# The scan moved into the FFN's layer norm, the searches ahead of the convolution, unread matmuls regrouped

## The chip, the cores and the metric

The kernel runs on one core of one Trainium2 chip. The metric is the device time of one execution in microseconds (us), as the median of repeated runs. Its engines are called PE (TensorE, the matrix unit), DVE (VectorE), ACT (ScalarE), POOL (GpSimd) and SP (SyncE, which issues most DMAs). They run side by side and wait for each other by semaphores.

## What is computed

A small language model tower over 8 sequences of 1024 tokens, 64 features wide: an embedding, an attention, an FFN with 8 experts of which one is taken, a state-space block and an FFN with 64 experts of which two are taken. Weight and bias set-up is left out here.

```python
h = tanh(concat(emb1[x // 128], emb2[x % 128]) @ W.T + b)
h = h + attention(layernorm(h))              # softmax(x x^T / 8) x, per sequence
h = h + ffn8(layernorm(h))                   # gelu, gate of 8, the best expert's output times its probability
# state-space block
xc = silu(layernorm(h) @ w1.T + b1)          # 64 -> 128 channels
y  = silu(batchnorm(conv1d(xc, 5 taps, per channel) + bd))
for t in range(1024):                        # the scan: per channel and state
    s  = exp(A) * s + y[t] * Bm
    ys[t] = sum(s * Cm) + Dv * y[t]
h = h + ys @ w2.T + b2
h = h + ffn64(layernorm(h))                  # router logits, top 2 of 64 experts, softmax gates
```

## The kernel before

The 8 sequences are the units of the tower. For each, tokens lie on 128 partitions in 8 tiles of 64 features. The work is a software pipeline written out by hand: `unit(q)` of each engine holds the attention and the 8-expert FFN of unit q (`front`), the state-space block and the router of unit q-1 (`back`, called `prev`), and the embedding and first layer norm of unit q+1 (`pre`). The order in which each engine's `unit` calls its steps is the order in which the engine runs them; every engine works through its own queue strictly in that order. After the tower (about 680 us) come the routing of tokens to the 64 experts, a loop over expert blocks, and a gather of the results.

A layer norm on DVE is made of `deviations` (sum, centred rows, squares, variance; L1077 to L1083), the root of the variance, `scaled` (L1109) and `split` (L1113, L1114), which writes the rows as two float16 parts for PE to transpose. The root is either nine small DVE instructions, or, in the five units of `ROOT_UNITS = range(2, LAST)`, that is 2 to 6, a power on GpSimd (L504). In these units `layernorm` takes a function `meanwhile`, which DVE runs between asking for the root and waiting for it.

The steps around the change, on DVE:

- `top_values` and `top_indices` find the two best experts of each token of unit q-2, from its router logits (`lg`, which lie in `up`). `top_indices` is called "the searches" here: eight MAX_INDEX and two copies (L1253 to L1256).
- `convolution(prev)` waits for ACT's first SiLU (L604), and its product goes to ACT's second SiLU (`silu2`, L610).
- `context(q)` waits for PE (L789) and adds the attention to h (L1142 to L1146).
- `scan(prev)` (L1214) reads the second SiLU and writes `gst`; PE waits for it.
- `one_hot` (L1261) prepares the embedding of unit q+1; SyncE loads further token ids behind it.
- `add_ssm(prev)` (L1222, L1223) waits for the state-space block's product on PE.

On PE, `ssm_out(prev)` multiplies the second SiLU by `ssm_w2d` (L851) and the scan by `ssm_w2bc` (L859), both float32 with 64 columns moving. From unit 2 on it also runs matmuls whose result nobody reads (`keep_warm`, L842, 512 columns in bfloat16, about 0.22 us each at the full clock): 3 at first, 6 ahead of the wait for the scan, 2 in the middle of the scan's product and 12 at its end. The transposes of the FFN's layer norm (L709) and its hidden layer (L720, twelve matmuls of 512 columns) stand behind them, and then the embedding (L730), the gate (L807) and the expert layer (L818).

```python
pool.wait_ge(var_ready, len(LN) * n + k + 1)
pool.tensor_tensor(st[:, 2, :], st[:, 1, :], neg_half[:, :], ALU.pow).then_inc(root_ready, 1)
```

Of the kernel before, what the change touches and what calls it, by code (L numbers as in the profile page):

```python
# [59 lines left out]
def lm_tower(nc, a, out):  # L60
    ctx = ExitStack()
    with ctx:
# [199 lines left out]
        ROOT_UNITS = range(2, LAST)  # L262
# [33 lines left out]
        def parity(g):  # L296
            return g.n % 2
# [51 lines left out]
        def alone(eng):  # L349

            eng.sem_inc(waits_passed, 1)
# [332 lines left out]
        def _(pe):  # L685
# [154 lines left out]
            def keep_warm(n):  # L840
                for _ in range(n):
                    pe.matmul(wide[0][:, :], ones[:, :], ffn_w1[:, 0:2, :].rearrange("p a n -> p (a n)"), start=True, stop=True)  # L842

            def ssm_out(q, warm):

                s = parity(q)
                if warm:
                    keep_warm(3)
                pe.wait_ge(silu2_done, q + 1)
                for t in range(T):  # L850
                    pe.matmul(outp[s][:, t * D:(t + 1) * D], ysilu[s][:, t * P:(t + 1) * P], ssm_w2d[:, :],  # L851
                              start=(t == 0), stop=False, skip_group_check=True)
                if warm:
                    keep_warm(6)
                pe.wait_ge(scan_done, q + 1)
                for t in range(T):
                    if warm and t == HALF:
                        keep_warm(2)
                    last = pe.matmul(outp[s][:, t * D:(t + 1) * D], gst[:, s, t * P:(t + 1) * P], ssm_w2bc[:, :],  # L859
                                     start=False, stop=(t == T - 1), skip_group_check=True)  # L860
                last.then_inc(mout_ready, 1)
                if warm:
                    keep_warm(12)

            def router(q, token_rows=False):
                s = parity(q)
# [117 lines left out]
        def _(dve):  # L984
# [4 lines left out]
            def step(ins):  # L989
                at[0] += 1  # L990
                ins.then_inc(dve_step, 1)
                dve.wait_ge(dve_step, at[0] if base[0] is None else base[0] + at[0])
# [75 lines left out]
            def bc(ap, shape):  # L1068
                return ap.to_broadcast(shape)
# [5 lines left out]
            def deviations(src, c, squares, st):  # L1075
                alone(dve)
                step(dve.tensor_reduce(st[:, 0, :], src, AX, ALU.add))  # L1077
                halves(lambda t: dve.scalar_tensor_tensor(c[:, t, :], bc(st[:, 0, t].unsqueeze(2), [P, HALF, D]), -1.0 / D,
                                                          src[:, t, :], ALU.mult, ALU.add))
                halves(lambda t: dve.tensor_tensor(squares[:, t, :], c[:, t, :], c[:, t, :], ALU.mult))  # L1080
                halves(lambda t: dve.tensor_reduce(st[:, 1, t], squares[:, t, :], AX, ALU.add))
                all_done()
                step(dve.tensor_scalar(st[:, 1, :], st[:, 1, :], 1.0 / D, LN_EPS, ALU.mult, ALU.add))  # L1083

            def root_asked():
                roots[0] += 1
                dve.sem_inc(var_ready, 1)  # L1087
                return roots[0]

            def root_there(n):  # L1090
                dve.wait_ge(root_ready, n)

            def root(st):
                x, y, t_, v = st[:, 1, :], st[:, 2, :], stat[:, 3, :], stat[:, 5, :]

                step(dve.tensor_scalar(y.bitcast(I32), x.bitcast(I32), -0.5, float(RSQRT_SEED), ALU.mult, ALU.add))

                step(dve.tensor_tensor(t_, y, y, ALU.mult))
                step(dve.tensor_tensor(t_, t_, x, ALU.mult))
                step(dve.tensor_scalar(v, t_, RSQRT_FIT[2], RSQRT_FIT[1], ALU.mult, ALU.add))  # L1100
                step(dve.tensor_tensor(v, v, t_, ALU.mult))
                step(dve.scalar_tensor_tensor(y, v, RSQRT_FIT[0], y, ALU.add, ALU.mult))

                step(dve.scalar_tensor_tensor(t_, y, -0.5, y, ALU.mult, ALU.mult))
                step(dve.tensor_tensor(t_, t_, x, ALU.mult))
                step(dve.scalar_tensor_tensor(y, t_, 1.5, y, ALU.add, ALU.mult))

            def scaled(c, dst, st):
                halves(lambda t: dve.tensor_tensor(dst[:, t, :], c[:, t, :], bc(st[:, 2, t].unsqueeze(2), [P, HALF, D]), ALU.mult))  # L1109
# [15 lines left out]
            def normalized(s):  # L1125
                return xn[s][:, :, 0:D]

            def layernorm(stage, q, meanwhile=None):
                s = parity(q)
                deviations(h[s][:, :, :], xc, normalized(s), stat)  # L1130
                n = root_asked() if meanwhile else root(stat)
                if meanwhile:
                    meanwhile()
                    root_there(n)
                scaled(xc, normalized(s), stat)
                split(stage, normalized(s), s)
# [73 lines left out]
            def scan(q):  # L1210

                s = parity(q)
                dve.wait_ge(silu2_done, q + 1)
                step(dve.tensor_tensor_scan(gst[:, s, 0:SEQ], bc(ssm_bn[:, 2:3], [P, SEQ]), ysilu[s], 0.0, ALU.mult, ALU.add))  # L1214
                dve.sem_inc(scan_done, 1)
# [26 lines left out]
            def top_values(q):  # L1242
                s = parity(q)
                alone(dve)
                for t in range(T):
                    last = dve.max(v8[s][:, t, :], lg[s][:, t, :])
                step(last)

            def top_indices(q):
                s = parity(q)  # L1250
                alone(dve)
                for t in range(T):
                    last = dve.max_index(i8[s][:, t, :], v8[s][:, t, :], lg[s][:, t, :])  # L1253
                step(last)
                step(dve.tensor_copy(top_val[:, q.tiles(), :], v8[s][:, :, 0:TOP]))
                step(dve.tensor_copy(top_idx[:, q.tiles(), :], i8[s][:, :, 0:TOP]))  # L1256
# [19 lines left out]
            def unit(q, front=True, back=True, pre=True):  # L1276
                prev, s = q.before(), parity(q)
                pool_roots = q.n in ROOT_UNITS
                if back and q.n < SEQS:
                    dve.wait_ge(tr_ready[0], TURNED[0] * (q.n + 1))  # L1280
                if back:
                    layernorm(2, prev, (lambda: top_values(prev.before())) if pool_roots else None)
                if back and 0 < prev.n != LAST - 1:
                    if not pool_roots:
                        top_values(prev.before())
                    if not pool_roots:
                        top_indices(prev.before())
                if back:
                    convolution(prev)
                if front:  # L1290
                    context(q)
                if back:
                    scan(prev)
                if pre:
                    one_hot(q.after())
                if front:
                    layernorm(1, q, (lambda: top_indices(prev.before())) if pool_roots else None)
                if back:
                    add_ssm(prev)
                    router_deviations(prev)  # L1300
                if pool_roots:
                    router_root = root_asked()
                    first_deviations(q.after())
                    first_root = root_asked()
                    root_there(router_root)
                    router_norm(prev)
                    root_there(first_root)
                    first_norm(q.after())
                else:
                    if back:  # L1310
                        root(stat)
                        router_norm(prev)
                    if pre:
                        first_deviations(q.after())
                        root(stat0)
                        first_norm(q.after())
                if front:
                    gate_maximum(q)
                if front:
                    gate_choice(q)  # L1320
                    select(q, range(HALF))
                if back:
                    logits(prev)
                if front:
                    select(q, range(HALF, T))
                    add_experts(q)
                if back and prev.n in (LAST - 2, LAST):
                    top_values(prev)
                    top_indices(prev)
# [125 lines left out]
```

## Time and profile before

| | |
|---|---|
| median of 3 runs | 937.09 us (936.37 to 947.12) |
| the profiled execution's own time | 938.12 us |
| its span, first to last instruction | 936.4 us |
| PE busy | 633.5 us (68%) |
| DVE busy | 577.7 us (62%) |
| GpSimd busy | 348.9 us (37%) |
| ScalarE busy | 324.3 us (35%) |
| mean granted TensorE clock | 0.845 of full |

Busy shares are means over stages that differ: the tower fills the first two thirds of the span, units 2 to 6 of it the time from about 180 to 495 us, and the expert blocks and the gather the last third.
### The profile page before, as it was taken

Reading aid. Unit: us, or ns where it says so; the run is one execution under the profiler, and the core shown is the slowest. Engines: PE = TensorE matmul, PEld = TensorE weight load, DVE = VectorE, ACT = ScalarE, POOL = GpSimd, SP = SyncE. Lnnn points to the kernel's source line nnn. Section 1 sums busy time; section 2 is a strip of 40 time slices with the busy share of each in tenths; the row PEclk is TensorE's granted clock in tenths of the full one; section 3 lists DMA queues with packets and bytes.
Section 4 is the critical chain, followed back from the end, with each engine's and each line's share of the span. In section 5 each row is a group of like instructions: output and inputs, shape, how many; then the busy total and the mean of one; then the engine's idle time right before and its main releaser. Section 6 shows DMA issues by size and latency. Waiting matters only on the chain.

```text
span 936.4 us, 14028 instructions
## 1 busy us (share of the span) xinstructions
PE 633.5 (68%) x4028; PEld 381.4 (41%) x4063; DVE 577.7 (62%) x1565; ACT 324.3 (35%) x745; POOL 348.9 (37%) x313
## 2 busy tenths in 40 slices
PE   2757665988989989989793568533399979980000
PEld 1333243445345354453451135221387767770000
DVE  4448889877788678677878966967822212234211
ACT  1531432554543724535441343102144434430000
POOL 1036661001001010020010177740177767757774
PEclk9977877998999989999997779756599989995555
DMA  4963220010000000000000030010054555542121
GB/s 121 371 119 67 46 48 21 1 23 1 1 23 1 1 23 1 1 1 1 1 1 0 4 114 26 25 35 0 23 123 132 126 109 128 133 112 67 36 47 30
DMA packets 80765, 50.19 MB, mean 54 GB/s; under 512 B 54592, under 2 KB 73408, under 8 KB 79552
## 3 DMA queue, kind: packets, MB, share of 16 engines
q1 hardware_dynamic: 70640, 40.84, 16.8%
q0 software_dynamic: 8192, 8.40, 4.0%
q8 instruction: 36, 0.59, 0.3%
q10 hardware_dynamic: 1872, 0.15, 0.2%
q14 instruction: 25, 0.20, 0.1%
HBM read 17.87 MB, written 23.10 MB: 44 GB/s over the span
## 4 chain that ended last, share of the span: by engine, by line
PE 49%; DVE 21%; POOL 13%; issue 11%; ACT 4%; DMA 2%; DVEq 0%; POOLq 0%; SPq 0%; ACTq 0%
PE wide L818 11%; PE wide L720 8%; POOL idx_all L526 7%; POOL xs_dram L514 6%; PE outp L751 5%; PE outp L966 4%; PE outp L807 3%; PE trp L709 2%; PE wide L741 2%; PE wide L743 2%; DVE gst L1214 2%; PE outp L859 2%; PE wide L842 2%; PE trp L789 2%; PE trp L720 2%
## 5 line engine op out<-in xcount | busy, mean ns | idle before, releaser
L514 POOL DMA_INDIRECT xs_dram<-xn_all,x_rows x128 | 128.8, 1006 | 146.1 <-DVEq L1374 107.7
L504 POOL TENSOR_TENSOR stat<-stat,neg_half 128x8 f32<-128x8 f32 x20 | 32.7, 1637 | 301.0 <-DVEq L1087 301.0
L818 PE MATMUL wide<-ffn_wd,ht 128*128 128x512 f32 x256 | 121.9, 616 | 2.7 <-DVEq L1187 2.7
L1420 DVE TENSOR_TENSOR ering<-outp,idx_all 128x64 f32<-128x64 f32 x256 | 40.2, 217 | 126.0 <-PE outp L966 110.7
L677 ACT ACTIVATE ht<-wide,moe_b 128x128 f32<-128x128 f32 x256 | 73.3, 368 | 114.3 <-PE wide L720 109.7
L555 ACT ACTIVATE xt<-trp 128x512 f16<-128x512 f16 (+1 forms) x56 | 34.4, 655 | 224.6 <-PE trp L709 224.6
L709 PE MATMUL trp<-ident,xs 128*128 128x128 f16 x384 | 34.1, 243 | 89.0 <-DVEq L1116 42.9
L720 PE MATMUL wide<-ering,moe_w 128*128 128x128 f16 x768 | 83.5, 231 | 8.3 <-DMA ering<-xs_dram 4.8
L966 PE MATMUL outp<-moe_w,ht 128*128 x512 | 71.1, 283 | 9.0 <-DVEq L1410 8.3
L720 PEld LDWEIGHTS wide<-ering,moe_w 128*128 x768 | 66.2, 100 | 20.8 <-issue 2.2
L526 POOL DMA_INDIRECT idx_all<-ys_dram,y_rows x64 | 64.1, 1001 | 26.8 <-issue 19.2
L709 PEld LDWEIGHTS trp<-ident,xs 128*128 128x128 f16 x384 | 27.0, 108 | 109.4 <-issue 108.7
L966 PEld LDWEIGHTS outp<-moe_w,ht 128*128 128x128 f32 x512 | 63.0, 194 | 16.8 <-issue 10.3
L526 POOL DMA_INDIRECT xn_all<-ys_dram,y_rows x64 | 60.4, 944 | 22.1 <-issue 19.2
L818 PEld LDWEIGHTS wide<-ffn_wd,ht 128*128 128x128 f32 x256 | 46.8, 195 | 48.8 <-issue 41.3
L741 PE MATMUL wide<-hots,xt 128*128 128x512 f16 x128 | 51.3, 400 | 5.6 <-DVEq L1367 4.4
L743 PE MATMUL wide<-hots,xt 128*128 128x512 f16 x128 | 50.6, 395 | 0.0
L569 ACT ACTIVATE ering<-wide 128x512 f32<-128x512 f32 x64 | 37.4, 598 | 31.5 <-PE wide L743 31.5
L1432 DVE TENSOR_TENSOR idx_all<-idx_all,gates 128x512 f32<-128x512 f32 x8 | 5.5, 692 | 66.9 <-DMA idx_all<-ys_dram,y_rows 66.8
L492 POOL CAST moe_w<-h_all 128x2048 bf16<-128x2048 f32 x12 | 25.0, 2083 | 55.9 <-DMA h_all<-in_L_ffn_W 55.4
L1178 DVE TENSOR_TENSOR gst<-wide,selp 128x512 f32<-128x512 f32 x64 | 41.7, 683 | 6.4 <-PE wide L818 4.9
L1206 DVE SCALAR_TENSOR_TENSOR ht<-up,ssm_taps,ht 128x512 f32<-128x512 f32 x64 | 43.0, 744 | 0.0
(217 smaller groups left out, 1201.2 us busy)
## 6 DMA issues: line engine op xcount, KB each, us to landing
xs_dram<-xn_all SPq DMA_DIRECT2D x8, 1024.0 KB, 10.8
ys_dram<-ering SPq DMA_DIRECT2D x64, 128.0 KB
idx_all<-idx_dram SPq DMA_DIRECT2D x8, 512.0 KB, 5.0
h_all<-in_L_ffn_W SPq DMA_DIRECT2D x8, 512.0 KB, 7.2
xs_dram<-xn_all,x_rows POOLq DMA_INDIRECT x128, 2.1
idx_all<-in_L_ffn_b SPq DMA_DIRECT2D x1, 2048.0 KB, 9.3
out<-h_all SPq DMA_DIRECT2D x8, 256.0 KB, 2.6
ering<-xs_dram SPq DMA_TRANSPOSE x64
```

Source lines behind the costliest of these rows:

```text
L514: pool.indirect_dma_start(out=xs_dram[half][:, :], out_offset=bass.IndirectOffsetOnAxis(ap=x_rows[half][:, k, t:t + 1], axis=0), in_=xn_al ...
L526: pool.indirect_dma_start(out=yg[half][:, k, t, :], out_offset=None, in_=ys_dram[half][:, :], in_offset=bass.IndirectOffsetOnAxis(ap=y_row ...
L677: last = act.activation(hbt[u][:, j * P:(j + 1) * P], wide[u][:, j * P:(j + 1) * P], ACT.Relu, bias=moe_b1[:, bass.ds(e, 1)])
L709: last = pe.transpose(trp[turn_bank(k)][:, :].bitcast(F16)[:, j * P:(j + 1) * P], rows_, ident16[:, :])
L720: last = pe.matmul(out_, moving if weights_move else w, w if weights_move else moving, start=(part == 0), stop=(part == PARTS - 1))
L741: pe.matmul(wide[i % 4][:, :], xt[s][:, m * P:(m + 1) * P], xt_high[s][:, g * 512:(g + 1) * 512], start=True, stop=False)
L743: pe.matmul(wide[i % 4][:, :], xt[s][:, m * P:(m + 1) * P], xt_low[s][:, g * 512:(g + 1) * 512], start=False, stop=True).then_inc(s_ready, 1)
L751: pe.matmul(outp[s if g == 0 else 1 - s][half, :], xn[s][:, m, 0:D], exps[i % 8], start=(m < 2), stop=(m >= T - 2)).then_inc(pv_done, 1)
L818: last = pe.matmul(wide[t % 4][:, :], ht[:, parity(q), c, t * P:(t + 1) * P], ffn_wd[:, c, :, :].rearrange("p d e -> p (d e)"), start=(c = ...
L966: last = pe.matmul(outp[o][:, j * D:(j + 1) * D], hbt[u][:, j * P:(j + 1) * P], moe_w2[:, bass.ds(e, 1), :].rearrange("p a n -> p (a n)"), ...
L1178: return dve.tensor_tensor(dtmp[s][:, t % 2, :, :], wide[t % 4][:, :].rearrange("p (d e) -> p d e", d=D), bc(selp[s][:, t, :].unsqueeze(1) ...
L1206: dve.scalar_tensor_tensor(dst, src, tap, dst, ALU.mult, ALU.add))
```

## The change

In units 2 to 6 three things move and nothing is added or taken away. DVE runs the searches of unit q-2 ahead of the convolution, where they stood inside the FFN's layer norm, between the question for the root and its answer. The scan takes that place, and one_hot, which stood between scan and layer norm, comes after the layer norm. On PE the unread matmuls around the scan's product go from 6 ahead and 12 behind to 14 ahead and 2 behind.

```diff
@@ ssm_out(q, warm), PE
                 if warm:
-                    keep_warm(6)
+                    keep_warm(14 if q.n + 1 in ROOT_UNITS else 6)
                 pe.wait_ge(scan_done, q + 1)
                 for t in range(T):
                     if warm and t == HALF:
@@
                 last.then_inc(mout_ready, 1)
                 if warm:
-                    keep_warm(12)
+                    keep_warm(2 if q.n + 1 in ROOT_UNITS else 12)
@@ unit(q), DVE
                 if back and 0 < prev.n != LAST - 1:
                     if not pool_roots:
                         top_values(prev.before())
-                    if not pool_roots:
-                        top_indices(prev.before())
+                    top_indices(prev.before())
                 if back:
                     convolution(prev)
                 if front:
                     context(q)
-                if back:
+                if pool_roots:
+                    layernorm(1, q, lambda: scan(prev))
+                elif back:
                     scan(prev)
                 if pre:
                     one_hot(q.after())
-                if front:
-                    layernorm(1, q, (lambda: top_indices(prev.before())) if pool_roots else None)
+                if front and not pool_roots:
+                    layernorm(1, q)
                 if back:
                     add_ssm(prev)
```

The order of instructions shows it. On DVE, between the layer norm of the state-space block and the convolution (`ht<-up` is the convolution, `i<-v,up` a search), the first of the five units reads, as a difference of after (+) against before:

```order
@@ -239,4 +239,7 @@
 L1113 CAST xs<-xn 128x4x64 x2
 L1114 TENSOR_TENSOR xs<-xn,xs 128x4x64 x2
+L1253 MAX_INDEX i<-v,up 128x8 x8
+L1255 COPY top_val<-v 128x16
+L1256 CAST top_idx<-i 128x16
 L1205 TENSOR_SCALAR ht<-up,ssm_taps 128x512 x2
 L1206 SCALAR_TENSOR_TENSOR ht<-up,ssm_taps,ht 128x512 x8
```

The ten instructions of the searches now stand in front of the convolution. On DVE from the end of `context` on, the same unit before (L1214 is the scan, L1261 one_hot, L1077 to L1083 the deviations, L1109 `scaled`):

```order
 L1146 TENSOR_TENSOR h<-h,xca 128x512
 L1214 SCALAR_TENSOR_TENSOR gst<-ssm_bn,ht 128x1024
 L1261 TENSOR_SCALAR hots<-idx_all,iota_p 128x2048
 L1077 TENSOR_REDUCE stat<-h 128x8
 L1078 SCALAR_TENSOR_TENSOR xca<-stat,h 128x256 x2
 L1080 TENSOR_TENSOR xn<-xca 128x4x64 x2
 L1081 TENSOR_REDUCE stat<-xn 128x4 x2
 L1083 TENSOR_SCALAR stat<-stat 128x8
 L1253 MAX_INDEX i<-v,up 128x8 x8
 L1255 COPY top_val<-v 128x16
 L1256 CAST top_idx<-i 128x16
 L1109 TENSOR_TENSOR xn<-xca,stat 128x4x64 x2
```

and after:

```order
 L1146 TENSOR_TENSOR h<-h,xca 128x512
 L1077 TENSOR_REDUCE stat<-h 128x8
 L1078 SCALAR_TENSOR_TENSOR xca<-stat,h 128x256 x2
 L1080 TENSOR_TENSOR xn<-xca 128x4x64 x2
 L1081 TENSOR_REDUCE stat<-xn 128x4 x2
 L1083 TENSOR_SCALAR stat<-stat 128x8
 L1214 SCALAR_TENSOR_TENSOR gst<-ssm_bn,ht 128x1024
 L1109 TENSOR_TENSOR xn<-xca,stat 128x4x64 x2
 L1113 CAST xs<-xn 128x4x64 x2
 L1114 TENSOR_TENSOR xs<-xn,xs 128x4x64 x2
 L1261 TENSOR_SCALAR hots<-idx_all,iota_p 128x2048
 L1222 TENSOR_TENSOR h<-outp,h 128x512
```

The scan went from ahead of the deviations to behind them, next to GpSimd's power, and one_hot from there to behind `split`. On PE, around the scan's product in the same unit (L859, with L842 the unread matmuls and L709 the transposes):

```order
@@ -153,9 +153,9 @@
 L842 MATMUL wide<-ffn_w,ones 128x512 x3
 L851 MATMUL outp<-ssm_w2d,ht 128x64 x8
-L842 MATMUL wide<-ffn_w,ones 128x512 x6
+L842 MATMUL wide<-ffn_w,ones 128x512 x14
 L859 MATMUL outp<-ssm_w2bc,gst 128x64 x4
 L842 MATMUL wide<-ffn_w,ones 128x512 x2
 L859 MATMUL outp<-ssm_w2bc,gst 128x64 x4
-L842 MATMUL wide<-ffn_w,ones 128x512 x12
+L842 MATMUL wide<-ffn_w,ones 128x512 x2
 L709 MATMUL trp<-ident,xs 128x128 x8
 L720 MATMUL wide<-xt,ffn_w 128x512 x12
```

Eight unread matmuls more stand ahead of the scan's product, and ten fewer between it and the transposes.

## Rows read from the trace of the kernel before

**Rows 1.** The page, part 4: the chain that ended last, by engine.

```profile
PE 49%; DVE 21%; POOL 13%; issue 11%; ACT 4%; DMA 2%; DVEq 0%; POOLq 0%; SPq 0%; ACTq 0%
```

**Rows 2.** That chain in order of time, units 2 to 6: start, length, what.

```profile
202.59 2.30 DVE gst L1214
...
209.96 3.16 issue
...
219.37 1.40 PE outp L730 x48
...
266.04 2.30 DVE gst L1214
...
399.44 3.16 issue
...
471.64 1.40 PE outp L730 x48
```

**Rows 3.** Timeline of DVE in unit 4: start, length, instruction, idle time before and its end.

```profile
318.95 0.88 DVE L1205 TENSOR_SCALAR ht<-up,ssm_taps 128x512 f32<-128x512 f32 x2 [4.40 <-ACT up L604]
...
328.38 2.29 DVE L1214 TENSOR_TENSOR_SCAN gst<-ssm_bn,ht 128x1024 f32<-128x1024 f32 x1
...
331.82 0.69 DVE L1077 TENSOR_REDUCE stat<-h 128x8 f32<-128x512 f32 x1 [0.24 <-DVE hots L1261]
...
334.74 0.17 DVE L1083 TENSOR_SCALAR stat<-stat 128x8 f32<-128x8 f32 x1
...
337.25 0.76 DVE L1109 TENSOR_TENSOR xn<-xca,stat 128x256 f32<-128x256 f32 x2
...
347.58 0.69 DVE L1077 TENSOR_REDUCE stat<-h 128x8 f32<-128x512 f32 x1 [3.60 <-ACT h L560]
```

**Rows 4.** The chain in order of time, unit 4, from the scan's product on.

```profile
330.79 1.10 PE outp L859 x8
...
333.16 1.51 PE wide L842 x7
...
335.75 3.16 issue
338.91 0.60 PE trp L709 x4
...
340.19 5.22 PE wide L720 x12
```

**Rows 5.** Stretches: busy time by engine with instructions, then PE's granted clock.

```profile
core 0: us, PE busy (x) PEld busy (x) DVE busy (x) ACT busy (x) POOL busy (x), PEclk, DMA share, GB/s
212.10:218.90 6.80, 5.52 (x19) 2.38 (x20) 5.52 (x15) 4.19 (x6) 0.57 (x1) 0.50 0.00 0
...
403.20:406.60 3.40, 3.10 (x10) 1.04 (x8) 3.09 (x7) 3.02 (x5) 0.00 (x0) 0.50 0.00 0
...
126.70:130.10 3.40, 2.66 (x22) 2.38 (x21) 2.60 (x4) 1.16 (x1) 1.82 (x1) 1.00 0.11 15
130.50:150.00 19.50, 3.67 (x16) 3.48 (x16) 18.59 (x25) 0.00 (x0) 14.24 (x4) 0.50 0.08 27
```

**Rows 6.** Timeline of POOL in unit 4.

```profile
335.04 1.64 POOL L504 TENSOR_TENSOR stat<-stat,neg_half 128x8 f32<-128x8 f32 x1 [22.43 <-DVEq L1087]
...
350.81 1.64 POOL L504 TENSOR_TENSOR stat<-stat,neg_half 128x8 f32<-128x8 f32 x1 [5.06 <-DVEq L1087]
```

**Rows 7.** Timeline of PE in unit 4, the unread matmuls ahead of the scan's product.

```profile
328.85 1.46 PE L842 MATMUL wide<-ffn_w,ones 128*128 128x512 bf16 x6
```

**Rows 8.** Timeline of ACT in unit 4, the first GELU.

```profile
341.93 0.69 ACT L588 ACTIVATE ht<-wide,ffn_b 128x512 f32<-128x512 f32 x1
```

**Rows 9.** Timeline of DVE in unit 1, the scan.

```profile
130.75 6.02 DVE L1214 TENSOR_TENSOR_SCAN gst<-ssm_bn,ht 128x1024 f32<-128x1024 f32 x1
```

**Rows 10.** Timeline of POOL in unit 1, two casts of one shape.

```profile
128.28 1.89 POOL L492 CAST moe_w<-h_all 128x2048 bf16<-128x2048 f32 x1 [8.00 <-DMA h_all<-in_L_ffn_W]
...
134.69 3.77 POOL L492 CAST moe_w<-h_all 128x2048 bf16<-128x2048 f32 x1
```

**Rows 11.** Timeline of DVE in unit 4, the product beside the second power.

```profile
350.82 0.81 DVE L1109 TENSOR_TENSOR gst<-xca,stat 128x256 f32<-128x256 f32 x2
```

## The prediction

> **What bounds the kernel now.** I began with the page's chain that ended last: PE carries 49% of it, DVE 21% [rows 1]. Then I read that chain in order of time, unit by unit, since the change touches units 2 to 6 alone. There the pattern repeats. I measure from s, the moment at which the context is added and DVE starts the scan. The FFN's hidden layer (L720 x12) ends, and the embedding (L730) starts, 16.78 us after s in unit 2 (219.37 against 202.59) [rows 2]. From there to the next unit's s it is 46.67 us, mostly PE's own work (266.04 against 219.37, the first of four such stretches, which agree to 0.02 us) [rows 2]. Over the five units, from 202.59 to 471.64, that is 269.05 us; less four times 46.67 it leaves 82.4, or 16.47 us a unit from s to the end of the hidden layer. Only this 16.47 can change, since what follows it starts from the embedding.
>
> What fills it, in unit 4 (s = 328.38): DVE runs the scan (2.29 us), one_hot, the deviations (331.82 to 334.91), the searches and, from 337.25 on, the scaled rows, which free PE's transposes at 338.91 [rows 3, 4]. PE has nothing after its unread matmuls from 335.75 on, and waits 3.16 us [rows 4]. The clock falls to half in that wait and stays there for 6.8 us in units 2, 4 and 6, and 3.4 us in units 3 and 5 [rows 5]. So L720 x12 takes 5.22 us [rows 4] where twelve at 0.216 (1.51 for 7) would take 2.6. Two things are therefore for sale: DVE's path to the transposes, and the clock.
>
> **The change, part by part.** *Searches.* They need 2.3 us (334.91 to 337.25) [rows 3]. Before the convolution DVE waits 4.40 us for the first SiLU [rows 3], and the searches wait for nobody, so they cost nothing there; 2.1 us of cover is left. Without that cover they would cost 2.3 us a unit.
>
> *Scan and power.* The scan leaves the stretch between context and deviations, and so does one_hot. Context ends at s. The deviations begin 0.24 later (their row has that pause), take 3.09, and the scan starts some 0.1 after them: s+3.4. It takes 2.29 and ends at s+5.7. GpSimd's power starts 0.13 behind the deviations (335.04 against 334.91) and takes 1.64 [rows 6], so it is done at s+5.1, inside the scan. The scaled rows start at s+5.8 instead of 337.25, which is s+8.87, and would free the transposes 1.66 later: s+7.5 in place of s+10.53. On DVE alone that is 3.1 us.
>
> *What is late next.* PE queues the second half of ssm_out in front of the transposes, and that half waits for the scan. It used to start at 330.79, s+2.41; now it is at s+5.8. At the full clock it takes 2.37 us with the two unread matmuls in its middle (330.79 to 333.16), plus two unread ones behind it, 0.43: the transposes can start at s+8.6, not s+7.5. L720 starts 1.28 behind them (338.91 to 340.19) [rows 4]: s+9.9, against s+11.81. That is 1.9 us a unit if the clock were as before. The transposes no longer wait for DVE but for PE's own queue.
>
> *Unread matmuls.* PE runs 14 behind the first half of ssm_out in place of 6. The first of them starts at 328.85, s+0.47 [rows 7], and 14 times 0.216 is 3.0: PE is busy until s+3.5. The scan's product comes at s+5.8, so they delay nothing. The ten taken away behind the scan stood in front of PE's 3.16 us wait, so that they cost nothing before; between the scan and the transposes they would now cost 2.2 us.
>
> *The clock.* This decides the sum. In before, PE's idle stretch begins at 209.96 in unit 2 and the clock is down from 212.1: 2.1 us later. In unit 5 it is 399.44 and 403.2: 3.8 us later [rows 2, 5]. Now PE idles from s+3.5, then does thin work, float32 matmuls of 64 columns. Thin work did not hold the clock in unit 1: PE was busy for 2.66 of 3.40 us with it, and the clock stood at 0.50 behind that [rows 5]. So I expect the fall between s+5.6 and s+7.3, earlier than before and now inside ssm_out instead of inside a wait. At half clock the sixteen L859 take 3.67 [rows 5] and four unread ones 4 times 0.435 (5.22 over 12): 5.41 in place of 2.8.
> - Fall in the middle, s+6.45: 0.65 us of the 2.8 are done, the other 2.15 become about 4.2. Transposes at s+10.65, L720 at s+12.0. A stretch of 6.8 ends at s+13.25; three matmuls are done by then, nine follow at 0.216: the end is at s+15.2. Gain 16.47 - 15.2 = 1.27 us.
> - Fall at once, s+5.6: transposes at s+11.2, L720 at s+12.6 (the transposes are slower too), and if the clock comes back 3.2 us into L720, at s+15.8, seven are done and five follow at 0.216: s+16.9. Loss 0.4 us.
> - No fall before L720 is over: its end is s+12.5, but then the GELUs come last. The first of them starts 3.02 us behind the transposes (341.93 against 338.91) and four take 2.76 [rows 4, 8]: s+14.4, where the gate's matmuls now start at s+17.87 (1.40 behind the end of L720, the embedding's time [rows 2]). Gain 3.5 us.
>
> I take the middle: 5 times 1.27 is 6.4 us.
>
> *The rest.* add_ssm now stands behind one_hot. DVE comes to it at about s+8.6 and its product is there between s+8.2 and s+10.4; before it was started at s+10.85, and there are 3.60 us of idling on DVE for the tanh ahead of the next need [rows 3], so this is at nothing; without that idle time it would be up to 2 us. one_hot comes 5 us later, and with it SyncE's load of the ids two units on, which has a whole unit of some 63 us to land: nothing. Everything behind unit 6 only moves earlier.
>
> **Scan beside GpSimd.** In unit 1 the same scan took 6.02 us, from 130.75 to 136.77 [rows 9]. GpSimd's instruction ahead of the cast at 134.69 was done just before that, and the scan ended 2.1 us later, about its own length; the cast in turn took 3.77 where its like takes 1.89 [rows 10]. The two engines took turns there. The power is nearer to the case, a GpSimd instruction of 8 elements a partition: where it runs beside DVE's two-input product (350.81 and 350.82), the product takes 0.81 against 0.76 alone, and the power 1.64 against 1.64 [rows 3, 6, 11]. So I price the scan's wait at 0.05; its bounds are 0 and 1.64. Should the scan be first, the power ends up to 1.64 behind it, s+7.4, and the transposes are freed at s+9.0: 0.4 later than PE at the full clock, and nothing at half clock.
> The Trainium skill, in SBUF — State Buffer, section SBUF: two separate sides, has DVE instructions with two SBUF inputs and GpSimd's instructions take a shared port pair as an exclusive lock for the whole instruction, and the loser blocks. Rows 9 and 10 agree with it, rows 11 show next to nothing of it for the power. By the rule the scan would wait for all of the power, and the sum would be the second rival's in place of the forecast.
>
> **The sum.** The profiled execution took 938.12 us (span 936.4), and 938.12 - 6.4 = 931.7. The median of the runs shown, 937.09, is 1.0 below it; on that scale it is 931 us.
>
> **Rivals.**
> 1. *The clock holds.* If 14 unread matmuls carry it over the 2.3 us wait, the gain is 3.5 us a unit, 17.5 in all: 920 us. For it: a wait of 2.3 us in place of 3.16, close to the shortest lag of 2.1 ahead of a fall [rows 2, 5], with more full work in front. Against: the thin half that follows at once. Chance 0.15.
> 2. *The scan waits for the whole power* (slower). Place: DVE between deviations and scaled rows. Price: 1.64 us on the scan, and since PE then idles from s+3.5 to s+7.4, the clock is surely down: ssm_out ends at s+12.8, L720 starts at s+14.1 and takes 4.2 to 5.2, end about s+18.6, 2.1 us a unit later than now: 937.1 + 10.6 = 948 us. It turns slower once the scan ends later than about s+6.3, on a straight line from the forecast (s+5.7) to this case (s+7.3). For it [rows 9, 10], against it [rows 11]. Chance 0.08.
> 3. *The clock falls as soon as the scan ends,* in nearly every unit: between no gain and 0.4 us lost a unit, 937 to 939 us. For it: the fall came 2.1 us into the idle stretch once [rows 2, 5], and here that is before PE has anything to do again. Chance 0.14.
>
> The forecast itself (925 to 936 us) has 0.60, and 0.03 is left for what I have not thought of. That the change does not do what it says is no rival here, since the order of instructions shows it.
>
> **The numbers.** The range goes from rival 1 to beyond rival 3 and part of the way to rival 2: 920 to 941. About 2%, 19 us, is what a measurement of this kernel can tell from no change. To be faster by that, every unit would have to win 3.7 us, more than the best case: 0.02. Slower by it needs more than rival 2 with something on top: 0.03. Within: 0.95.
>
> **What would show it.** In the new profile: DVE's wait for the first SiLU down from 4.4 to about 2.1 us; the scan at 2.3 us, 3.4 behind the context; PE's first L859 at s+5.8; the 3.16 us wait of the transposes gone and a wait of about 2.3 us ahead of L859 in its place; the clock down inside L859 in most units; L720's end at s+15.2 on the mean. I am wrong if the scan or the power is longer (rival 2), if the half-clock stretches don't start between s+5.6 and s+7.3, or if the 46.67 us behind L720 no longer holds.

## The result and the profile after

The changed kernel took 932.41 us as the median of 20 runs (921.52 to 937.81), the kernel before 941.5 over 20 runs of its own (932.23 to 948.42). The ratio is 0.9899, with a 95% interval of 0.986 to 0.9938: about 9.5 us faster on 937.09. This ratio, and those with an interval below, leave out runs more than 1.5% above the fastest of their kernel; by the means of all 20 runs of each it is 0.989 as well. The forecast was 6.4 us faster, 931 us in a range of 920 to 941; the change is within the 2% that it gave 0.95. The profiled execution took 936.72 us, which is among the longer ones of the changed kernel, and its span is 935.0 us, 1.4 less than before. That small difference hides two larger ones of opposite sign, as the chain in order of time shows. First the page's chain by engine, to be read against [rows 1]:

```profile
span 935.0 us, 14038 instructions
...
PE 48%; DVE 24%; POOL 13%; issue 8%; ACT 4%; DMA 2%; DVEq 0%; POOLq 0%; SPq 0%; ACTq 0%
```

"issue", engines that wait for nothing the profile shows, fell from 11% to 8%. The chain of the changed kernel in order of time, units 2 to 6 (start, length, what), against [rows 2]:

```profile
213.93 2.35 DVE gst L1214
...
274.59 2.35 DVE gst L1214
...
284.78 1.40 PE outp L730 x48
...
334.79 2.35 DVE gst L1214
...
348.24 1.40 PE outp L730 x48
...
469.09 1.40 PE outp L730 x48
```

The scan now starts 3.35 us behind the context, so that s, the end of the context, is 210.58 in unit 2, 271.24 in unit 3, 331.44 in unit 4. Unit 2 begins 8.0 us later than before (210.58 against 202.59), although the two programs differ up to there only in the searches some 12 us ahead of it, which delay nothing: it comes out of units 0 and 1, as is shown below. From there to the end of unit 6's hidden layer it takes 469.09 - 210.58 = 258.5 us, where it was 269.05 [rows 2]. So the five units won 10.5 us and the start lost 8.0; behind unit 6 it is 465.9 against 464.8 us.

DVE in unit 4 of the changed kernel (timeline: start, length, instruction, idle time before), against [rows 3]:

```profile
322.08 0.88 DVE L1205 TENSOR_SCALAR ht<-up,ssm_taps 128x512 f32<-128x512 f32 x2 [2.15 <-ACT up L604]
...
331.56 0.69 DVE L1077 TENSOR_REDUCE stat<-h 128x8 f32<-128x512 f32 x1
...
334.47 0.17 DVE L1083 TENSOR_SCALAR stat<-stat 128x8 f32<-128x8 f32 x1
334.79 2.34 DVE L1214 TENSOR_TENSOR_SCAN gst<-ssm_bn,ht 128x1024 f32<-128x1024 f32 x1
337.63 0.76 DVE L1109 TENSOR_TENSOR xn<-xca,stat 128x256 f32<-128x256 f32 x2 [0.50 <-DVE gst L1214]
...
339.61 0.75 DVE L1261 TENSOR_SCALAR hots<-idx_all,iota_p 128x2048 bf16<-128x2048 bf16 x1
341.70 0.69 DVE L1222 TENSOR_TENSOR h<-outp,h 128x512 f32<-128x512 f32 x1 [1.34 <-PE outp L859]
```

The wait ahead of the convolution went from 4.40 to 2.15 us, as forecast; since DVE still waits there for the first SiLU, the convolution is no later for the searches. The scan takes 2.34 us beside the power, 0.05 more than alone. The power in the same unit (timeline of GpSimd), against [rows 6]:

```profile
334.78 1.64 POOL L504 TENSOR_TENSOR stat<-stat,neg_half 128x8 f32<-128x8 f32 x1 [19.11 <-DVEq L1087]
```

It starts 0.01 us ahead of the scan and is as long as ever. PE in unit 4, against [rows 4, 7]:

```profile
331.90 3.19 PE L842 MATMUL wide<-ffn_w,ones 128*128 128x512 bf16 x14
337.24 1.97 PE L859 MATMUL outp<-ssm_w2bc,gst 128*128 128x64 f32 x8 [2.15 <-DVEq L1215]
...
342.31 1.06 PE L709 MATMUL trp<-ident,xs 128*128 128x128 f16 x8
343.63 2.74 PE L720 MATMUL wide<-xt,ffn_w 128*128 128x512 f16 x6 [0.26 <-ACT xt L555]
```

The wait has moved from the transposes (3.16 us) to the scan's product (2.15 us), and the transposes follow PE's own queue. Unit 4 is the unlucky one: the clock is down when the product starts, and stays down for 10.2 us. The five half-clock stretches (busy time by engine, then the granted clock), against [rows 5]:

```profile
core 0: us, PE busy (x) PEld busy (x) DVE busy (x) ACT busy (x) POOL busy (x), PEclk, DMA share, GB/s
217.70:221.10 3.40, 3.40 (x20) 2.73 (x18) 2.69 (x5) 0.17 (x1) 0.00 (x0) 0.50 0.13 45
279.20:282.50 3.30, 3.04 (x15) 1.67 (x15) 2.84 (x5) 1.61 (x3) 0.00 (x0) 0.50 0.27 84
337.20:347.40 10.20, 9.90 (x37) 6.25 (x38) 6.91 (x17) 3.74 (x5) 0.81 (x1) 0.50 0.18 54
402.10:405.40 3.30, 3.30 (x19) 2.69 (x17) 2.61 (x5) 0.16 (x1) 0.00 (x0) 0.50 0.00 0
463.50:466.80 3.30, 3.04 (x16) 1.67 (x15) 2.84 (x5) 1.60 (x3) 0.00 (x0) 0.50 0.00 0
```

The clock fell in all five units: at s+5.7 in unit 4, just as the product starts (s+5.8), and inside the product in the others, at s+7.1 in units 2 and 5 and s+7.9 in units 3 and 6. The forecast was s+5.6 to s+7.3. What was not forecast either: in four of five units it was back after 3.4 us, not after 6.8. From the end of the hidden layer to the next context it is 46.66 us (331.44 against 284.78), as before.

### The profile page after: what moved, and what is told of

Read it like the earlier page. It is cut to its first block, busy times and chain, and to the rows that moved or that the text cites. A ratio compares the mean times of both kernels' runs of the same rounds, so it can differ in the third digit from the quotient of the medians.

```text
span 935.0 us, 14038 instructions
## 1 busy us (share of the span) xinstructions
PE 641.3 (69%) x4053; PEld 387.6 (41%) x4053; DVE 584.8 (63%) x1565; ACT 323.4 (35%) x745; POOL 345.7 (37%) x313
## 4 chain that ended last, share of the span: by engine, by line
PE 48%; DVE 24%; POOL 13%; issue 8%; ACT 4%; DMA 2%; DVEq 0%; POOLq 0%; SPq 0%; ACTq 0%
PE wide L818 11%; POOL idx_all L526 7%; PE wide L720 7%; POOL xs_dram L514 6%; PE outp L751 5%; PE outp L966 4%; PE outp L807 3%; PE wide L741 3%; DVE ht L1206 2%; PE trp L709 2%; PE wide L743 2%; PE outp L859 2%; ACT xt L555 2%; PE trp L720 2%; PE trp L789 2%
## 5 line engine op out<-in xcount | busy, mean ns | idle before, releaser
L514 POOL DMA_INDIRECT xs_dram<-xn_all,x_rows x128 | 126.4, 988 | 150.1 <-DVEq L1375 111.7
L709 PE MATMUL trp<-ident,xs 128*128 128x128 f16 x384 | 34.2, 246 | 69.3 <-DVEq L1116 48.2
L709 PEld LDWEIGHTS trp<-ident,xs 128*128 128x128 f16 x384 | 28.3, 110 | 89.3 <-issue 89.1
L741 PE MATMUL wide<-hots,xt 128*128 128x512 f16 x128 | 52.9, 413 | 5.6 <-DVEq L1368 4.4
L1206 DVE SCALAR_TENSOR_TENSOR ht<-up,ssm_taps,ht 128x512 f32<-128x512 f32 x64 | 55.6, 939 | 0.0
L743 PE MATMUL wide<-hots,xt 128*128 128x512 f16 x128 | 52.2, 408 | 0.0
```

Source lines behind the costliest of these rows:

```text
L514: pool.indirect_dma_start(out=xs_dram[half][:, :], out_offset=bass.IndirectOffsetOnAxis(ap=x_rows[half][:, k, t:t + 1], axis=0), in_=xn_al ...
L709: last = pe.transpose(trp[turn_bank(k)][:, :].bitcast(F16)[:, j * P:(j + 1) * P], rows_, ident16[:, :])
L741: pe.matmul(wide[i % 4][:, :], xt[s][:, m * P:(m + 1) * P], xt_high[s][:, g * 512:(g + 1) * 512], start=True, stop=False)
L743: pe.matmul(wide[i % 4][:, :], xt[s][:, m * P:(m + 1) * P], xt_low[s][:, g * 512:(g + 1) * 512], start=False, stop=True).then_inc(s_ready, 1)
L1206: dve.scalar_tensor_tensor(dst, src, tap, dst, ALU.mult, ALU.add))
```

## The experiments

One measure serves all of them, since nothing before unit 2 enters it: the start of the gate's first matmul (L807) behind the end of the context, mean of units 2 to 6, called g. It is read from PE's timeline. The way from there to the next context is 45.4 us in every unit of the kernels before and after, so g decides. "Unread" is the count of unread matmuls ahead of the scan's product, in its middle and behind it. "Fell" counts the units in which the clock fell between the end of the context and the gate's first matmul. The last column is the mean time of all runs over that of the kernel before in the same comparison.

| kernel | DVE's order | unread | g, us | fell, of 5 | ratio to before (95% interval) | by all runs |
|---|---|---|---|---|---|---|
| before | before | 6, 2, 12 | 17.71 | 5 | 1 | 1 |
| before, again | before | 6, 2, 12 | 17.20 | 5 | 0.9944 (0.989 to 0.9999) | 1.000 |
| DVE's order alone | after | 6, 2, 12 | 18.80 | 5 | 1.010 (1.0037 to 1.0164) | 1.009 |
| unread matmuls alone | before | 14, 2, 2 | 17.58 | 5 | 1.0022 (0.9978 to 1.0066) | 1.001 |
| searches alone | searches only | 6, 2, 12 | 16.67 | 5 | 0.993 (0.9885 to 0.9975) | 0.994 |
| after | after | 14, 2, 2 | 15.60 | 5 | 0.9899 (0.986 to 0.9938) | 0.989 |
| after, again | after | 14, 2, 2 | 14.36 | 3 | 0.9795 (0.9733 to 0.9857) | 0.985 |
| 19 ahead | after | 19, 2, 2 | 13.74 | 0 | 0.9744 (0.9688 to 0.9799) | 0.977 |
| 25 ahead | after | 25, 2, 2 | 13.74 | 0 | 0.9813 (0.9738 to 0.9889) | 0.984 |
| 14 and no more | after | 14, 0, 0 | 15.28 | 5 | 0.9774 (0.9685 to 0.9863) | 0.986 |
| 19 and no more | after | 19, 0, 0 | 13.18 | 1 | 0.9789 (0.9727 to 0.985) | 0.978 |
| 25 and no more | after | 25, 0, 0 | 12.98 | 0 | 0.9715 (0.9651 to 0.9778) | 0.975 |

The ratios carry what units 0 and 1 happen to do in each run, and the two columns part where a kernel's runs lie in two groups: the kernel before against itself is 0.994 by one and 1.000 by the other, "14 and no more" 0.977 and 0.986. So differences below 1% between two ratios say little. g orders the kernels, but it is read from one profile of each (two of before and of after).

**The two controls.** Nothing is edited.

> The kernel before, once more, as a control for what varies by itself. If the variation lies in units 0 and 1, where DVE and GpSimd hold each other up, the start of unit 2's scan moves by several us between two executions of the same program (202.6 in the first profile), while the five units from there to the end of unit 6's hidden layer take 269 us again, within 3 us (the half-clock stretches come out longer or shorter by unit). If the five units themselves vary by 10 us, the difference seen between before and after in them proves nothing.

> The kernel after, once more, as a control. The scan's product on PE starts 5.80 us behind the context in every unit again, since nothing in it depends on the clock. The clock again falls 5.6 to 8 us behind the context, but in other units for other lengths, so that the gate's matmuls start 15.0 to 16.2 us behind the context on the mean (15.6 in the first profile). If the mean is over 17, the gain seen in that profile was a matter of luck.

The kernel before began unit 2's scan at 200.76 us this time, 1.8 us earlier, which is less than I expected, and its five units took 267.7 us to the gate's matmuls of unit 6, against 270.3 the first time by the same measure. The changed kernel took 253.5, against 259.8. So the difference in the five units is 10.5 us between the first two profiles and 14.2 between the second, where a kernel against itself differs by 2.6 (before) and 6.3 (after). What varies is where the clock falls: the product started 5.80 us behind the context in every unit, but in the second profile of the changed kernel the clock held in units 3 and 5. Its stretches:

```profile
208.00:455.00 247.00, 224.49 (x1392) 122.49 (x1401) 203.76 (x539) 123.45 (x239) 26.89 (x17) 0.99 0.02 7
219.90:223.30 3.40, 2.92 (x16) 2.00 (x17) 2.82 (x4) 1.24 (x3) 0.00 (x0) 0.50 0.22 73
339.40:342.70 3.30, 2.82 (x15) 1.76 (x15) 2.72 (x5) 1.38 (x3) 0.00 (x0) 0.50 0.20 63
458.90:462.20 3.30, 2.82 (x14) 1.67 (x15) 2.84 (x5) 1.60 (x3) 0.00 (x0) 0.50 0.00 0
```

In the units without a fall g is 13.74, in the three others 14.8. My expectation of 15.0 to 16.2 for the mean was too cautious.

**DVE's order alone.** The unread matmuls stay as they were.

```diff
-                    keep_warm(14 if q.n + 1 in ROOT_UNITS else 6)
+                    keep_warm(6)
-                    keep_warm(2 if q.n + 1 in ROOT_UNITS else 12)
+                    keep_warm(12)
```

> DVE's order is that of the kernel after, the unread matmuls are as before (6 ahead of the scan's product, 12 behind). If the regrouping was needed, as I think, PE idles for 4 us ahead of the product, the clock falls there, and twelve unread matmuls stand between the product and the transposes (2.6 us at the full clock, 5.2 at half): the gate's matmuls start about 19 us behind the context in place of 15.7 after and 17.9 before, and the whole is 5 to 10 us slower than before. The rival, that DVE's order alone brings the gain and the unread matmuls matter little: 15.7 to 16.5 us, the whole 7 to 11 us faster than before.

g is 18.80, worse than before, and the whole is 1% slower, as expected. The chain of waits in unit 2 and the stretch of the clock there:

```profile
216.05 1.38 PE outp L859 x8
217.43 0.85 PE wide L842 x2
218.28 1.60 PE outp L859 x8
219.88 4.47 PE wide L842 x12
```

```profile
216.80:223.50 6.70, 6.70 (x23) 3.87 (x23) 5.14 (x13) 0.00 (x0) 0.00 (x0) 0.50 0.25 78
```

The product starts at s+5.8 here too, but PE has then idled for 3.88 us, the clock is down from 0.7 us into it, and the twelve unread matmuls, once run while PE had to wait anyway, take 4.47 us in front of the transposes. DVE won 3 us on its own path and PE lost more.

**The unread matmuls alone.** DVE's order is that of before, the counts are 14, 2 and 2.

> The unread matmuls stand as after (14 ahead, 2 behind), DVE's order is as before. The rival has the gain come from the regrouping, that is from the clock: then this kernel shows shorter half-clock stretches and is 5 to 10 us faster. I expect nothing: the 14 delay the scan's product by 1.1 us, PE idles for 4.2 us ahead of the transposes in place of 3.2, the clock falls as before, and the gate's matmuls start 17.5 to 18.5 us behind the context; the whole within 3 us of before.

Nothing is won, as expected. g is 17.58, between the two profiles of before. The chain of waits in unit 4:

```profile
328.62 3.02 PE wide L842 x14
331.64 0.84 PE outp L859 x8
...
334.18 4.34 issue
...
339.59 4.24 PE wide L720 x12
```

The product is done early and PE then waits 4.34 us for the same transposes. So neither half brings the gain: alone they are +1.3 and about 0 us a unit against the mean of the two profiles of before (17.46), together -2.5 (14.98 on the mean of two). The scan's new place makes PE's queue the bound, and the regrouping empties that queue.

**The searches alone.** They go ahead of the convolution, and nothing takes their place beside the power.

```diff
-                    if not pool_roots:
-                        top_indices(prev.before())
+                    top_indices(prev.before())
...
-                    layernorm(1, q, (lambda: top_indices(prev.before())) if pool_roots else None)
+                    layernorm(1, q, (lambda: None) if pool_roots else None)
```

> Before with the searches alone moved ahead of the convolution; nothing stands beside GpSimd's power in the FFN's layer norm then, and DVE waits for it (1.64 us and some 0.15 around it). If the searches are free where they now stand, the convolution starts no later and only the difference is won: 2.3 us of searches for 1.8 of waiting, the transposes about 10.0 us behind the context in place of 10.53, the whole 1 to 3 us faster. The rival, that the searches push something back in their new place, has the stretch from the gate's matmuls to the next context longer than 45.2 us and the whole no faster or slower. Either way the scan's move, and not the searches', carries most of DVE's 3.1 us.

The transposes start 9.99 us behind the context in each unit, as worked out. The rows of DVE in unit 4 (convolution and scaled rows):

```profile
323.91 0.88 DVE L1205 TENSOR_SCALAR ht<-up,ssm_taps 128x512 f32<-128x512 f32 x2 [2.17 <-ACT up L604]
...
341.60 0.76 DVE L1109 TENSOR_TENSOR xn<-xca,stat 128x256 f32<-128x256 f32 x2 [1.81 <-POOL stat L504]
```

2.17 us of cover are left ahead of the convolution, so the searches are free there, and 1.81 us of waiting for the power stand where they were. The mean g fell by 0.8 us, 0.3 more than the transposes gained; shorter half-clock stretches may be the rest (3.4 us in four of the five units, where the two profiles of before have 3.4 in two and in four). The scan's move is worth the other 2.5 us of DVE's path, from s+9.99 to the s+7.5 that is found below.

**19 and 25 unread matmuls ahead.** One number differs from the kernel after.

```diff
-                    keep_warm(14 if q.n + 1 in ROOT_UNITS else 6)
+                    keep_warm(25 if q.n + 1 in ROOT_UNITS else 6)
```

> The kernel after with 25 unread matmuls ahead of the scan's product in place of 14, so that PE never idles between the context and the product (25 times 0.216 is 5.4, from 0.5 to 5.9 us behind the context). If the clock is what is left to win, it no longer falls in most units, the product takes 2.4 us in each, and the gate's matmuls start 14.4 to 14.7 us behind the context in place of 15.7: another 5 to 6 us of the whole. If the thin work of the product itself brings the clock down, nothing is won against after, and the unread matmuls only take their 0.1 us.

> The kernel after with 19 unread matmuls ahead in place of 14: PE idles for about 1.2 us ahead of the scan's product, in place of 2.2 (14) and none (25). If the length of the idle stretch decides, the clock holds in most units or all, and the gate's matmuls start 13.7 to 14.3 us behind the context. If any idling there, followed by thin work, is enough, it falls as with 14 and the start is about 15.5.

In both the clock holds in all five units from the context to the gate, and g is 13.74 in every unit, so that the thin product alone does not bring the clock down. PE in unit 4 with 19 (one row) and with 25, and with 25 the granted clock from unit 2 to the context of unit 6:

```profile
325.67 1.10 PE L859 MATMUL outp<-ssm_w2bc,gst 128*128 128x64 f32 x8 [1.07 <-DVEq L1215]
```

```profile
328.94 5.56 PE L842 MATMUL wide<-ffn_w,ones 128*128 128x512 bf16 x25
334.34 1.05 PE L859 MATMUL outp<-ssm_w2bc,gst 128*128 128x64 f32 x8
...
336.92 0.61 PE L709 MATMUL trp<-ident,xs 128*128 128x128 f16 x8
338.00 2.76 PE L720 MATMUL wide<-xt,ffn_w 128*128 128x512 f16 x12 [0.46 <-ACT xt L555]
```

```profile
205.00:450.00 245.00, 231.38 (x1446) 125.36 (x1445) 203.91 (x539) 123.82 (x239) 26.17 (x16) 1.00 0.03 7
```

So the clock is what was left, 1.2 us a unit on the mean of the two profiles of after. With 19, PE still idles for 1.07 us ahead of the product and the clock holds; with 14 it idles for 2.15 us and the clock fell in 8 of 10 units. g is lower than expected for 25 (14.4), since the GELUs end 5.3 us behind the start of the transposes (13.74 against 8.44) where I had counted 5.8.

**None in the product and none behind it.** With 14, 19 and 25 ahead.

```diff
-                        keep_warm(2)
+                        keep_warm(0 if q.n + 1 in ROOT_UNITS else 2)
...
-                    keep_warm(2 if q.n + 1 in ROOT_UNITS else 12)
+                    keep_warm(0 if q.n + 1 in ROOT_UNITS else 12)
```

> 14 unread matmuls ahead of the scan's product, none in it and none behind. If the four are dispensable wherever the clock is up and a burden where it is down (0.43 us each there), this beats the kernel after: the gate's matmuls start 0.8 to 1.5 us earlier a unit, 13.5 to 14.8 us behind the context on the mean. If they carry the clock over the product after an idle stretch of 2.2 us, it falls in all five units (in 8 of 10 units with them, by two profiles) and the mean start is 15 to 16.5.

> 19 ahead, none in the product and none behind. With 19, 2 and 2 the clock held in all five units; if the 1.2 us of idling alone decides it holds here as well and the gate's matmuls start 12.9 to 13.2 us behind the context, as with 25, 0 and 0. If the four were what carried it, it falls in some units and the mean is 13.5 to 15.5.

> 25 unread matmuls ahead of the scan's product, none in its middle and none behind. PE then comes to the transposes at about 7.9 us behind the context, in place of 8.44 with 25, 2 and 2. If the four are needed for the clock, it falls in some units between the product and the hidden layer, and the mean start of the gate's matmuls is 14 to 15 us, worse than the 13.74 of the kernel with all of them. If they are not, the clock stays up everywhere, the start is 12.9 to 13.3, and the whole is another 2 to 4 us faster than with 25, 2 and 2.

With 25 ahead the four are a burden: without them the transposes start 7.64 us behind the context (7.85 in unit 4), g is 12.98, and the ratio is 0.9715 (915.23 us), the lowest of the table and below that of both kernels, though its interval overlaps those of the kernels with 19 and with 25, 2 and 2. PE's queue is still the bound there, but only just: in unit 4 DVE's scaled rows start 0.35 us later than in the others (s+6.19 against s+5.84, see the end) and the transposes wait for them until s+7.85, so that in the other units DVE frees them at about s+7.5, against s+7.64 by the queue. With 14 ahead the four may help: without them the clock fell in all five units, and stayed down for 6.8 us in four of them, where it was 3.4 us with them in seven of eight. But these four falls also came earlier. Two rows of the kernel without them, units 2 and 5, and the product of unit 2 with 25 ahead:

```profile
208.80:215.60 6.80, 6.54 (x30) 4.62 (x30) 5.70 (x15) 3.06 (x4) 0.00 (x0) 0.50 0.40 76
...
393.10:396.50 3.40, 3.14 (x17) 1.92 (x16) 2.75 (x5) 2.17 (x3) 0.00 (x0) 0.50 0.00 0
```

```profile
209.17 1.77 PE outp L859 x16
```

In the 13 units with 14 ahead in which the clock fell, it was down for 3.4 us wherever it fell at s+7.1 or later (eight units, one of them without the four) and for 6.8 or 10.2 us wherever it fell at s+7.0 or earlier (five units, one of them, with 10.2, with the four). So the moment of the fall sorts the lengths better than the four do, and these runs don't separate the two. What the four cost (0.8 us at the full clock) and what goes with them about cancel: g is 15.28, between the two profiles of after. With 19 the clock fell once, in unit 2, where it held in all five with 19, 2 and 2. That, and the two units of after in which it held, point to the four matmuls as part of what holds it, as far as one profile of each can tell.

**Units 0 and 1.** The runs of the kernel before lie in two groups: of 17 of them, six took 935.5 to 937.8 us, one 940.2 and ten 945.6 to 948.7. DVE's order alone, the unread matmuls alone and the searches alone have two such groups as well. In the twelve profiles unit 2's context ended either at 200.8 to 203.2 us (seven) or at 210.0 to 212.2 (five: after, after again, DVE's order alone, the searches alone and 25 ahead). Of the kernels with two clear groups, the profiled execution is in the lower group where the context ended early (before, before again, the unread matmuls alone) and in the upper one where it ended late (DVE's order alone, the searches alone). The kernels with 19 and with 25 ahead, whose DVE programs are the same, differ in it too (201.50 and 210.11), so it is not the change that decides. In these two units GpSimd splits the experts' weights beside DVE. The timeline of DVE in the changed kernel there, and that of GpSimd at the same time, with the same DVE instruction in the kernel before at the end:

```profile
108.06 3.93 DVE L1098 TENSOR_TENSOR stat<-stat 128x8 f32<-128x8 f32 x1
...
112.22 1.75 DVE L1100 TENSOR_SCALAR stat<-stat 128x8 f32<-128x8 f32 x1
...
128.09 17.89 DVE L1206 SCALAR_TENSOR_TENSOR ht<-up,ssm_taps,ht 128x512 f32<-128x512 f32 x8
```

```profile
107.88 4.08 POOL L496 TENSOR_TENSOR h_all<-h_all,moe_w 128x2048 f32<-128x2048 f32 x1
112.03 1.92 POOL L492 CAST moe_w<-h_all 128x2048 bf16<-128x2048 f32 x1
```

```profile
103.72 0.17 DVE L1098 TENSOR_TENSOR stat<-stat 128x8 f32<-128x8 f32 x1
```

A DVE instruction of 8 elements a partition, 0.17 us otherwise, takes until GpSimd's 4.08 us are over. In all five profiles with the late unit 2 this instruction takes 3.9 us once, in the seven others 0.95 us at most. So the late start goes with DVE's short instructions meeting GpSimd's long ones, and unit 2 then starts 7 to 11 us later. That the meeting is the cause is not shown: no run took it away.

## Why the prediction was right, and where it was not

- *The searches are free ahead of the convolution.* Right: 2.15 us of cover left, 2.1 forecast, and the experiment with them alone shows it.
- *DVE's path, 3.1 us shorter.* Right: the scan starts at s+3.35 (3.4), its product at s+5.80 (5.8). With 25 and no more, DVE frees the transposes at about s+7.5 (7.5).
- *PE's queue is what is late next.* Right: the transposes follow the product, at s+8.44 with the clock up (8.6), and DVE's order alone with the twelve unread matmuls behind is slower than before.
- *Scan and power do not hold each other up.* Right: 2.34 us (0.05 priced), 1.64 us. The second rival is out.
- *The clock falls inside the product, s+5.6 to s+7.3.* Half right: in the first profile it fell at s+5.7, twice at s+7.1 and twice at s+7.9, and in the second three times between s+7.7 and s+8.0 and in two units not at all. Five of the eight falls are outside the range, which the prediction itself had named as a sign of being wrong. Where it fell late, little of the product was left to the half clock.
- *"A stretch of 6.8 ends at s+13.25", and 1.27 us a unit.* This is the step that was mis-sized. The stretch was 3.4 us in seven of the eight units in which the clock fell, and a unit won 2.1 us in the first profile (17.71 to 15.60) and 2.5 on the mean of two each. I had carried over the long stretches of before, where an idle stretch of 3.16 us and then transposes stood behind the fall. The term rests on a fall in the middle, s+6.45, and a length of 6.8. With 14 and no more, where it fell at s+6.0 to s+7.0, the length was indeed 6.8; in the changed kernel seven of eight falls came at s+7.1 or later, and there it was 3.4. So the moment of the fall was off, and in these units the length goes with it. The hidden layer ended at s+14.4 on the mean of the first profile ((258.5 - 4 times 46.67) / 5), where s+15.2 was forecast. Why the clock falls when it does stays open.
- *Only the stretch from s to the hidden layer's end can change.* Right for units 2 to 6. But the time of the whole also has the 8 to 10 us of units 0 and 1 in it, which I did not see in three runs of 936 to 947 us.
- *Rival 1, the clock holds, 3.5 us a unit.* Not this kernel's case, but that of two units in ten, and of the kernels with 19 and 25 ahead and the four kept. Its price by the measured g is 3.7 us (17.46 to 13.74). *Rival 3* was unit 4 of the first profile alone: s+5.7, with g at 18.04 against 18.26 before.

The sum was 6.4 us, against some 9.5 by the ratio and 10.5 and 14.2 in the five units by the two pairs of profiles. Sign and cause are right; the clock's price was set too high and the gain came out too small.

## What to carry to other kernels

When a step on one engine is moved so that another engine waits at an earlier place, what that engine has queued behind the wait must move too: each half of this change alone, DVE's order and the unread matmuls, was worth nothing or less. In this kernel the filler work belonged in front of the wait, and enough of it to leave PE at most 1.07 us of idle time (19 to 25 and not 14); once the clock held, what stood in and behind the product was a cost. Read an interval of one stage from the trace when another stage of the same kernel varies by as much as the gain.

## What was not expected of the hardware

- A half-clock stretch between context and gate lasted 3.4, 6.8 or, once, 10.2 us; with 14 unread matmuls ahead the long ones were those that began by s+7.0; the same program had no stretch in one unit and one of 3.4 us in the next (the second profile of after).
- DVE and GpSimd hold each other up for whole instructions where GpSimd's is 128x2048 (3.93 us in place of 0.17), and by 0.05 us or less where it is 128x8 (2.34 us in place of 2.29 for the scan, the power at 1.64). The Trainium skill, in SBUF — State Buffer, section SBUF: two separate sides, has DVE instructions with two SBUF inputs or in a 2-port mode and GpSimd's instructions lock a shared port pair for the whole instruction, while the other fully blocks. Units 0 and 1 agree with it; the power does not, in the measured 0.05 us, as far as its 1.64 us, a rough span as all of GpSimd's in the profile, can be taken for the time in which it holds the pair.
- In unit 4, and there alone, 0.50 us pass between the scan and the scaled rows (337.63 in the timeline above), in the kernels with 14 and with 25 alike, and the scaled rows start 0.35 us later than in the other units; the start of the transposes shows it only with 0 unread matmuls in and behind the product (7.85 against 7.64). What it is stays open.
